# A zero-strip test one group sooner, strip ends over seven groups, and stores and opening loads that change queues

### Which function is being tuned?

```python
# layer 0
h = relu(layernorm(x))
deg = adj.sum(axis=1, keepdims=True)
neigh = adj @ h / (deg + 1.0)
x = x + concat([h, neigh], -1) @ W.T
# layer 1
h = relu(layernorm(x))
support = h @ weight
mask = (adj != 0)
rank = cumsum(mask, axis=1)
deg = rank[:, -1:]
k = minimum(deg, 100.0)
pos = rank - (deg - k)
w = mask * where(pos > 0, 0.5 ** (k - pos), 0.0)
x = x + w @ support + bias
```

### What does the change do?

- The tile whose mask ScalarE makes is the first of the group instead of the last, and `find_zeros` for a group runs one group sooner: after `fetch_before` of tile 2 of the group three before it, instead of beside the first relu of the group two before it. Group 2's runs before the loop.
- The pieces of a strip's end move from groups 0 to 5 of the next strip to groups 0 to 7, and VectorE's first piece is cut into two.
- The nine opening loads are issued by ScalarE instead of SyncE; the stores of codes are issued by SyncE instead of ScalarE, in the queue that `put_before` uses, at the end of their own group.
- The sixth strip has 8 direct groups instead of 10, so two more groups are stored.
- At a strip's last group the pending direct product goes ahead of the first `l0` of the next strip.

```diff
 RING = 3
-OWN_TILE = GROUP - 1
+OWN_TILE = 0
...
-DIRECT_GROUPS = (0, 2, 4, 6, 8, 10, 10, 12)
+DIRECT_GROUPS = (0, 2, 4, 6, 8, 8, 10, 12)
...
         @block.sync
         def _(sp):
-            def load(n):
-                sp.dma_start(adj[:, n % SLOTS, :], adj_groups[n]).then_inc(adj_in[n % SLOTS], 16)
-
-            def load_x(q):
-                t0, t1 = pieces[q]
-                sp.dma_start(x_all[:, t0:t1, :], x_t[:, t0:t1, :]).then_inc(x_in[q], 16)
-
-            load_x(0)
-            load_x(1)
-            load_x(2)
-            load(0)
-            load_x(3)
-            load(1)
-            load_x(4)
-            load(2)
-            load(3)
...
 
+            def store(n):
+
+                m = stored_index(n)
+                sp.wait_ge(relu_done, relus(n, GROUP - 1, 1))
+                sp.dma_start(codes[m], code[:, m % RING].rearrange("p k i -> p (k i)")).then_inc(code_out[m % RING], 16)
+
             put_before(0)
             put_before(1)
             for n in range(total):
                 s, g = divmod(n, groups)
                 if n + 2 < total:
                     put_before(n + 2)
+                if not is_direct(n):
+                    store(n)
...
             pool.wait_ge(fills, 2)
-            for half, value, base in ((0, 0.0, -GROUP), (1, 1.0, -OWN_TILE)):
+            for half, value, base in ((0, 0.0, -OWN_TILE - 1), (1, 1.0, -OWN_TILE)):
...
 
-            end_at = {(0, 0): [end_agg], (4, 0): [end_h1t], (4, 2): [end_support], (4, 3): [end_own]}
+            end_at = {(0, 0): [end_agg], (5, 2): [end_h1t], (6, 0): [end_support], (6, 2): [end_own]}
...
...
                     opens = g == groups - 1 and k == 0
                     if opens:
                         rank(n, k, 1)
+                        for t in waiting:
+                            direct(t)
                     if n + 1 < total:
                         l0(n + 1, k)
                     if not opens:
                         rank(n, k, 1)
                     if k == totals_at and n + 2 < total:
                         totals(n + 2)
-                    for t in waiting:
-                        direct(t)
+                    if not opens:
+                        for t in waiting:
+                            direct(t)
                     waiting = [GROUP * n + k] if is_direct(n) else []
...
         @block.scalar
         def _(act):
+            def open_load(n):
+                act.dma_start(adj[:, n % SLOTS, :], adj_groups[n]).then_inc(adj_in[n % SLOTS], 16)
+
+            def load_x(q):
+                t0, t1 = pieces[q]
+                act.dma_start(x_all[:, t0:t1, :], x_t[:, t0:t1, :]).then_inc(x_in[q], 16)
...
                 if n >= RING:
 
-                    act.wait_ge(rank_done, 2 * GROUP * (n - RING + 1))
-                nc.scalar.activation(mask[:, n % RING, OWN_TILE, :], adj[:, n % SLOTS, OWN_TILE * STRIP:],
+                    act.wait_ge(rank_done, 2 * (GROUP * (n - RING) + OWN_TILE + 1))
+                nc.scalar.activation(mask[:, n % RING, OWN_TILE, :], adj[:, n % SLOTS, OWN_TILE * STRIP:(OWN_TILE + 1) * STRIP],
                                      ACT.Abs_reciprocal_sqrt, scale=ZERO_SCALE, bias=ZERO_BIAS).then_inc(zeros_ready, 1)
...
 
-            def store(n):
-
-                m = stored_index(n)
-                act.wait_ge(relu_done, relus(n, GROUP - 1, 1))
-                act.dma_start(codes[m], code[:, m % RING].rearrange("p k i -> p (k i)")).then_inc(code_out[m % RING], 16)
-
...
 
-            end_at = {(0, 1): [partial_copy], (0, 2): [rank_v_copy], (3, 0): [x1_std], (4, 1): [h1t_copy],
-                      (4, 3): [support_hi], (5, 1): [support_lo, own_copy]}
+            end_at = {(0, 1): [partial_copy], (0, 2): [rank_v_copy], (4, 0): [x1_std], (5, 2): [h1t_copy],
+                      (6, 1): [support_hi], (7, 1): [support_lo, own_copy]}
             early_at = {(12, 3): [ht_copy]}
             squares_at = {(0, 3): 3, (2, 0): 4}
             x_std_at = {(1, 2): 3, (2, 2): 4}
+
+            load_x(0)
+            load_x(1)
+            load_x(2)
+            open_load(0)
+            load_x(3)
+            open_load(1)
+            load_x(4)
+            open_load(2)
+            open_load(3)
...
+            find_zeros(2)
...
                     relu(n, k, 0)
-                    if k == 0 and n + 2 < total:
-                        find_zeros(n + 2)
                     relu(n, k, 1)
                     if k == 0 and n + SLOTS < total:
                         load(n + SLOTS)
-                    if k == 0 and n and not is_direct(n - 1):
-                        store(n - 1)
                     if n == 0 and k == 1:
                         fetch_before(1)
                     if (k, 1) == fetch_at and n + 2 < total:
                         fetch_before(n + 2)
+                    if k == 2 and 3 <= n + 3 < total:
+                        find_zeros(n + 3)
...
 
                     dve.wait_ge(rank_done, 2 * GROUP * (n - RING + 1))
-                nc.vector.tensor_scalar(mask[:, n % RING, 0:OWN_TILE, :].rearrange("p k i -> p (k i)"),
-                                        adj[:, n % SLOTS, 0:OWN_TILE * STRIP], 0.0, None, ALU.not_equal
+                nc.vector.tensor_scalar(mask[:, n % RING, OWN_TILE + 1:, :].rearrange("p k i -> p (k i)"),
+                                        adj[:, n % SLOTS, (OWN_TILE + 1) * STRIP:], 0.0, None, ALU.not_equal
                                         ).then_inc(mask_ready, 1)
...
-            def x1_mix(e):
+            def x1_scale(e):
 
                 dve.wait_ge(lin_done, e + 1)
                 dve.wait_ge(agg_done, e + 1)
...
                 if e:
                     dve.wait_ge(own_ps, e)
                 step(nc.vector.tensor_tensor(t_a[:], e1_ps[:].rearrange("p (t f) -> p t f", f=F), per_tile(10), ALU.mult))
+
+            def x1_mix(e):
...
+
+            end_at = {0: [x1_scale], 1: [x1_mix], 2: [x1_centre], 3: [x1_var], 4: [h1_part], 6: [residue]}
...
                     degree(s)
-                if s and g == 0:
-                    x1_mix(s - 1)
-                if s and g == 1:
-                    x1_centre(s - 1)
-                if s and g == 2:
-                    x1_var(s - 1)
-                if s and g == 3:
-                    h1_part(s - 1)
-                if s and g == 4:
-                    residue(s - 1)
+                for part in end_at.get(g, []) if s else []:
+                    part(s - 1)
...
             e_last = strips - 1
-            end_late = {1: [x1_mix, x1_centre, x1_var], 5: [h1_part], 9: [residue]}
+            end_late = {1: [x1_scale, x1_mix, x1_centre, x1_var], 5: [h1_part], 9: [residue]}
```

### Where does the old version spend its time?

The page is one execution under the profiler, slowest core; times in us unless marked ns, Lnnn a source line. Parts: engine busy times, 40 slices in busy tenths (PEclk is TensorE's granted clock), DMA queues, the critical chain, the costliest instruction groups (busy, mean ns, idle before and its releaser), DMA issues.

```text
span 1188.6 us, 18132 instructions
## 1 busy us (share of the span) xinstructions
PE 1120.2 (94%) x7135; PEld 479.7 (40%) x7149; DVE 980.6 (83%) x570; ACT 904.2 (76%) x1172; POOL 50.5 (4%) x76
## 2 busy tenths in 40 slices
PE   3899999999999999999999999999999999999998
PEld 1433343334334433443344344444444444444443
DVE  7399889998987899789977987798778887877876
ACT  2678768887787778777887888778877788787863
POOL 2000000000000000000000000000000000010000
PEclk9999989999999999999999999999999999999999
DMA  8599979997998699769976987779767874587772
GB/s 353 195 369 387 381 279 362 391 380 286 347 383 331 252 346 395 282 239 349 378 262 254 341 309 275 273 285 336 281 253 253 336 266 183 216 284 271 282 275 89
DMA packets 46179, 356.77 MB, mean 300 GB/s; under 512 B 7504, under 2 KB 8528, under 8 KB 29712
## 3 DMA queue, kind: packets, MB, share of 16 engines
q10 hardware_dynamic: 28800, 299.91, 67.1%
q1 hardware_dynamic: 15072, 51.75, 12.0%
q0 software_dynamic: 2224, 3.97, 1.1%
HBM read 312.57 MB, written 41.94 MB: 298 GB/s over the span
## 4 chain that ended last, share of the span: by engine, by line
PE 66%; DVE 19%; ACT 6%; issue 5%; ACTq 2%; DMA 1%; POOL 0%; DVEq 0%; SPq 0%; POOLq 0%
PE l L483 22%; PE rank L461 10%; DVE deg_acc L990 10%; PE part L499 7%; PE tot L446 7%; PE rank L660 5%; PE part L660 5%; DVE mask L976 4%; ACT code L729 3%; PE part L461 2%; PE e L520 1%; PE e L545 1%; ACTq L736 1%; ACT mask L702 1%; ACT w_direct L724 1%
## 5 line engine op out<-in xcount | busy, mean ns | idle before, releaser
L483 PE MATMUL l<-adj,h_all 128*64 128x512 f32 x2048 | 529.7, 596 | 2.4 <-ACT neigh_t L748 2.4
L990 DVE TENSOR_TENSOR deg_acc<-deg_acc,adj 128x4096 f32<-128x4096 f32 x117 | 516.9, 4418 | 0.0
L976 DVE TENSOR_SCALAR mask<-adj 128x3072 bf16<-128x3072 f32 x128 | 225.3, 1760 | 99.6 <-PE rank L461 78.3
L461 PE MATMUL rank<-mask,here 128*64 128x512 bf16 x1264 | 245.2, 385 | 28.9 <-ACT code L729 20.8
L724 ACT ACTIVATE w_direct<-rank 128x512 int16<-128x512 f32 x312 | 181.0, 598 | 51.3 <-PE rank L461 45.4
L729 ACT ACTIVATE code<-rank 128x1024 uint8<-128x1024 f32 (+1 forms) x184 | 166.6, 911 | 55.4 <-PE rank L461 54.3
L483 PEld LDWEIGHTS l<-adj,h_all 128*64 128x64 f32 x2048 | 146.7, 137 | 79.3 <-issue 11.9
L461 PEld LDWEIGHTS rank<-mask,here 128*64 128x64 bf16 x1264 | 73.1, 109 | 225.7 <-issue 78.3
L702 ACT ACTIVATE mask<-adj 128x1024 bf16<-128x1024 f32 x128 | 135.1, 1056 | 2.3 <-DMA adj<-adj_t 2.3
L499 PE MATMUL part<-w_direct,support 128*64 128x512 bf16 x832 | 125.0, 379 | 0.0
L729 ACT ACTIVATE code<-part,rank_bias 128x1024 uint8<-128x1024 f32 x68 | 75.9, 1116 | 46.7 <-PE part L461 46.7
(11 more groups left out here) (158 smaller groups left out, 846.5 us busy)
## 6 DMA issues: line engine op xcount, KB each, us to landing
adj<-adj_t ACTq DMA_DIRECT2D x124, 2048.0 KB, 9.0
codes<-code ACTq DMA_DIRECT2D x76, 512.0 KB, 11.0
adj<-codes SPq DMA_DIRECT2D x42, 512.0 KB, 4.9
adj<-adj_t SPq DMA_DIRECT2D x4, 2048.0 KB, 17.2
mask<-codes SPq DMA_DIRECT2D x16, 512.0 KB, 5.1
code<-codes SPq DMA_DIRECT2D x9, 512.0 KB, 4.7
deg_acc<-codes SPq DMA_DIRECT2D x9, 512.0 KB, 4.4
mask<-before SPq DMA_DIRECT2D x256, 4.0 KB
```

Source lines behind the costliest of these rows:

```text
L461: ins = nc.tensor.matmul(bank[rows, chunks[c]], matrix[:, rows], mask[:, n % RING, k, chunks[c]], start=True, stop=True, skip_group_check= ...
L483: ins = nc.tensor.matmul(l0_ps[halves[c], :], h_all[:, place(tau), :], adj[:, n % SLOTS, cols], start=tau == 0, stop=True, skip_group_chec ...
L976: nc.vector.tensor_scalar(mask[:, n % RING, 0:OWN_TILE, :].rearrange("p k i -> p (k i)"), adj[:, n % SLOTS, 0:OWN_TILE * STRIP], 0.0, None ...
L990: nc.vector.tensor_tensor(deg_acc[:], deg_acc[:], adj[:, n % SLOTS, :], ALU.add).then_inc(deg_added, 1)
```

### How long did it take before?

| | before |
|---|---|
| time, median of 3 runs | 1190.34 us |
| the profiled execution's own time | 1190.37 us |
| its span | 1188.6 us |
| PE (matmul) busy | 1120.2 us (94%) |
| VectorE busy | 980.6 us (83%) |
| ScalarE busy | 904.2 us (76%) |
| HBM read and written | 312.57 and 41.94 MB, 298 GB/s over the span |
| chain of waits, by engine | PE 66%, DVE 19%, ACT 6%, issue 5%, ACTq 2%, DMA 1% |

### What did the forecast say?

TensorE and ScalarE were taken to run in lockstep up to the last strip, with DMA 99% busy in stored groups. Terms -6 - 4 + 14 - 3 - 7 + 1 = -5 us gave 1185.5 us, predicted as 1186 us, between 1173 and 1201.

### What happened to the run time?

New time over old: 1.006, so slower.

The change made the kernel slower: 1197.89 us (median of four runs, 1196.23 to 1199.15) against 1190.6 us for the kernel before on the same chip, a ratio of 1.006 with a 95% interval of 1.0042 to 1.0077. The profiled execution took 1197.32 us, its span is 7.0 us longer than before. The prediction said 1186 us.

What follows compares the result with a forecast made beforehand.

Steps and rivals of the forecast that it cites:

- Direct groups: Direct groups: the moved test exceeds the 0.55 us slack after the fourth relu, TensorE waits about 0.4 us; 14 us lost.
- Steady stored groups: Stored groups: test leaves the first relu's way; 0.15 us granted of at most 0.4 us, DMA 99% busy; 6 us gained.
- The strip ends: Strip ends: spreading them removes TensorE's waits for VectorE, estimated at 1 us a strip, 7 us gained in all.
- The first direct group of each strip: First direct group of each strip: the test no longer stands in the way; about 4 us gained in all.
- The opening: Opening: first put of counts no longer queues behind 8 MB of loads, TensorE's 3.2 us wait goes; 3 us gained.
- That the stores' issue costs ScalarE nothing: Stores of codes: moving them off ScalarE gives nothing, since they are issued while it computes.
- Two more stored groups: Sixth strip: two more groups stored instead of direct cost about 1 us.
- The way to a slower kernel that the prediction named: Stored groups stay at 6.70 us, strip ends gain nothing, direct groups lose 22 us; near 1205 us; slower given 0.34.

### Why the prediction failed

The main cause of the measured outcome is the moved zero test: with the test alone put back to its old place the changed kernel took 1184.23 us instead of 1197.89 us, and the test alone, on the kernel before, made it 0.94% slower (0.65% to 1.23%). A ScalarE instruction of 1.05 us now stands between the fetch of the totals and the relu of the group's fourth tile. It delays that relu by 0.83 us in a direct group, and TensorE's next rank waits for that relu.

The prediction priced the moved test at a net loss of 4 us (-6 and -4 us in stored and first direct groups, +14 us in direct ones) and expected 10 us back from the strip ends and the opening. Two steps failed. The test cost 13.3 us of span: the first group of each strip, which the sum lacked, cost 7 us, the gain of 4 us in the first direct groups did not come, and part of the rest stays open. And the strip ends, forecast at -7 us, gave nothing in the changed kernel. A stored group is one whose weights are stored as codes; a direct group is multiplied at once; an interval runs from one fetch of totals to the next.

- Direct groups, forecast as a loss of 14 us because the slack of 0.55 us between the fourth relu and the next rank is shorter than the test: right. By its own figures TensorE would wait 0.50 us (1.05 less 0.55), where the prediction says 0.4 and 0.45 us; measured, a steady direct group grew by 0.34 us, from 7.75 to 8.09 us, 11.3 us in all. With the test put back in direct groups alone the time fell from 1197.89 to 1186.63 us.
- Steady stored groups, forecast as a gain of 0.15 us each because DMA was 99% busy: the mechanism was right, the size wrong. They gained 0.37 us (6.70 to 6.33 us), 12 us in 33 of them instead of 6 us. The busy share of 99% at 385 GB/s was not a ceiling: the changed kernel moved 402 GB/s there, and the kernel before had moved 423 GB/s in its opening. The Trainium skill, "DMA: Bandwidth & Descriptors", section "Where 436 GB/s comes from", puts the fabric's ceiling at 435 GB/s, which these two rates stay under. It also says there that for transfers between HBM and SBUF the HBM side, at about 358 GB/s or half of a stack's bandwidth, is what binds; the 402 and 423 GB/s of this one core went beyond that. Some loads did come late: ScalarE waited 3 times, 6.6 us, in the changed kernel, and 11 times, 9.3 us, with the test alone moved, where the stores are still in the loads' queue.
- The strip ends, forecast as a gain of 7 us from spreading them, because TensorE would no longer wait for VectorE: this step failed. Those waits were counted as time that would come back. In the changed kernel 6.0 us of one such wait went, but 5.4 us of waits for late masks came at the same strip ends. With the test put back altogether both were gone, and still the five intervals from the fourth to the ninth group of the fourth strip took 36.89 us against 37.11 us before, a gain of 0.2 us instead of 1 us: of the 0.84 us that TensorE had waited for VectorE, 0.38 us came back as a wait for a relu that the other wait had covered; some 0.24 us more is not accounted for. With the ends put back on the old schedule the changed kernel took 1195.79 us, no slower.
- A term that the sum lacked: a strip's first group. There ScalarE makes, between the same fetch and the next relus, a copy for the strip's first rows; the test came on top of it, and the interval grew by 1.0 us in each of seven strips, 7 us. With the test put back in this group and in the direct ones, the time was 1182.7 us and the interval 6.99 us.
- The first direct group of each strip, forecast as a gain of 4 us because the test would leave TensorE's way: it gained about 0.1 us a strip, 7.36 to 7.28 us in the fourth. Two waits of TensorE for relus, 0.41 and 0.17 us, went there, and one of 0.69 us came: the test now stands ahead of the fourth relu of the stored group before, and the first direct relus follow later.
- The opening, forecast as a gain of 3 us because the first counts no longer queue behind the loads: right. With the queues alone changed the kernel took 1186.45 us, 0.44% less than before (0.29% to 0.59%), of which 3.1 us lie in the first six intervals; in the changed kernel these are 2.1 us shorter. That the stores' issue costs ScalarE nothing was right as well: with the queues alone changed the steady period stayed at 6.70 us.
- Two more stored groups, forecast at 1 us: the stage of stored codes grew by 3.4 us, from 157.2 to 160.7 us counted from its first product to the end, and the sixth strip took 2.2 us less than the seventh, which has two more direct groups. That leaves about 1.2 us.
- The pending direct product ahead of the next strip's first `l0` was not in the sum: with the test put back, the interval to a strip's last group took 8.08 us instead of 8.46 us, a gain of 0.38 us a strip; in the changed kernel 8.28 us. No run changed this order alone.

Against the forecast sum of -5 us, the strip ends were 7 us too hopeful, 7 us of the strips' first groups were missing, and the first direct groups were 3.5 us too hopeful; the stored groups were 6 us better and the direct ones 3 us. That is 8.5 of the 12 us between -5 us and the 7.0 us by which the span grew. That the measured time still lies between the stated 1173 and 1201 us is in part luck: the better stored groups offset most of the missing 7 us. The way to a slower kernel that the prediction named was half right: the strip ends gave nothing and the direct groups paid, but stored groups did not stay at 6.70 us (its stated terms, +22 and -3 us, would also give 1209 us and not 1205).

Against the kernel with the test put back, the three measured terms of the test (-11 us in the steady stored groups, +11 and +7 us) make 7 of the 13.3 us between the spans. The rest is spread: 1.8 us from the last fetch on, where the granted clock was lower, 1.8 us in the second strip, where a load came late (8.60 instead of 6.84 us), 1.5 us in the opening and 1.4 us at the strip ends; 1.6 us the other way lie at the end of the first strip, where the clock had fallen for a shorter time. What is left, about 1 us, was not taken apart.

### What carries over to other kernels?

When an instruction is moved out of one wait, look at the row that it lands in: take the slack between the last instruction before it and the engine that waits for the next one, in each kind of stage, and set the instruction's duration against it. Here the new place cost 11 us in one kind of group and gained 12 us in the other, and a strip's first group, which the sum had left out, cost 7 us more. A wait that ends can uncover another behind it: TensorE's waits for VectorE at the strip ends were 0.84 us a strip, and ending them brought 0.2 us. So look which wait comes next at the same place before counting the first as a gain.

### What did the runs show of the hardware?

A busy share of 0.99 of the DMA engines still left room: 385 GB/s became 402 GB/s at a share of 1.00, so this share, the time that the packets took, was no ceiling by itself. Nor does it give the rate: with the queues alone changed, the same window had 397 GB/s at a share of 0.99, and the period was still 6.70 us.

The granted TensorE clock fell at the end of the first strip in every kernel. These windows are those of the kernel with the test back in direct groups (engines' busy us, then the granted clock, DMA share, GB/s):

```profile
144.00:147.00 3.00, 1.77 (x15) 1.16 (x16) 1.17 (x1) 1.56 (x3) 0.00 (x0) 1.00 1.02 395
147.00:150.00 3.00, 3.00 (x17) 3.00 (x16) 0.60 (x2) 0.95 (x2) 0.00 (x0) 0.51 0.36 148
150.00:153.00 3.00, 3.00 (x16) 2.80 (x18) 2.83 (x4) 0.00 (x0) 2.01 (x1) 0.50 0.00 0
153.00:156.00 3.00, 3.00 (x12) 0.88 (x10) 0.74 (x1) 0.82 (x1) 0.00 (x0) 0.50 0.35 87
```

Before it fell, TensorE had waited 1.6 us for ScalarE and 1.4 us for VectorE (it was busy for 1.77 of the 3 us from 144 us on), and from 146.21 us it worked on products one column wide; the clock then stood at 0.50, the 1.2 GHz level, for about 9 us. The interval around it took 15.95 us here and 12.66 us in the changed kernel, where the clock stood there for about 3 us: 3.3 us that no part of the edit explains. In the changed kernel it fell once more, to a mean of 0.77 between 1027 and 1034 us, just before the first product of stored codes at 1034.94 us. With the test back in direct groups alone it did so too (0.76 between 1020 and 1027 us); the kernel with the test put back altogether stood at 1.00 at that place.
